# A gated MLP and a linear layer with per-sequence adapters, in split fp32: the zero matmuls around the short chunk taken out

## The chip, the cores and the metric

The kernel runs on one core of a Trainium2 chip. The time is the device time of one execution in microseconds (us); lower is better. The kernel before took 244.78 us (median of three runs, 244.57 to 245.3).

## The reference

The input x has 8 sequences of 128 tokens with 512 features. Each sequence has an index into 16 adapters for the first layer (`idx`) and one into 5 adapters for the second (`lab`).

```python
# layer 1: gated MLP, F = 1376, adapters of rank 16, scale 0.5
gate = x @ Wg.T + 0.5 * (x @ Ag[idx].T) @ Bg[idx].T
up   = x @ Wu.T + 0.5 * (x @ Au[idx].T) @ Bu[idx].T
act  = silu(gate) * up
x    = x + act @ Wd.T + 0.5 * (act @ Ad[idx].T) @ Bd[idx].T
# layer 2: linear, one adapter of rank 32 out of 5, scale 0.5
x    = x + x @ W.T + 0.5 * (x @ A[lab]) @ B.T
```

All of it is float32.

## The kernel before, in words

Everything is kept transposed: features lie on the 128 partitions and the 1024 tokens on the free axis. Each float32 operand is split into a high part (`*_hi`, a cast to fp32r on ScalarE) and the rest (`*_lo`, a subtraction on VectorE, on GpSimd for a part of the adapters' B). A product is then three matmuls, hi by hi, hi by lo and lo by hi, summed in PSUM (`product`, line 697).

The 1376 features of the MLP are cut into 11 chunks. Chunk 1 is the short one with 96 rows; its 32 free rows are given to the adapters' first step: the stationary operand of `short_chunk` (line 741) holds 96 columns of gate (or up) weights and 32 columns of the A matrices of a pair of sequences, so one set of matmuls gives the chunk's gate (or up) rows in partitions 0 to 95 of two PSUM banks and t = A x in partitions 96 to 127.

TensorE's order of work around the change is written out by hand:

1. chunk 0, gate and up (lines 773 and 697), into four banks;
2. `short_chunk` for gate, k = 0 to 3, 24 matmuls of 256 columns for two halves (n) of 512 tokens, hence 12 for each k; t_done is raised at its end. Then up, k = 0 to 2;
3. the gate adapters of chunks 0 and 1 (`gate_up_adapters`, line 716: four matmuls of 256 columns for each chunk, one for each pair of sequences), which add B t to the gate banks. They wait for the t stack, which VectorE (L597, L529) and ScalarE (L408, L409) build in SBUF from the t rows: `t_again_ready`, `t_lo_ready`, and for `b_ready` from GpSimd (L328);
4. `short_chunk` for up, k = 3, and t_done again;
5. the gate half of chunk 2 (after `silu_done` 1, since it takes the banks of chunk 0's gate), the up adapters of chunks 0 and 1 after the second t stack, the up half of chunk 2 and its adapters;
6. `step` for chunks 3 to 10: 48 matmuls of 512 columns and eight adapter matmuls for each; then the adapters' down step (L827), the down projection, the second layer and the output.

The zero matmuls: `short_chunk` has `stop=False` on all its products. After the last product of each half of the tokens (k = 3, j = 1) a matmul of the 128x32 bf16 tile `zeros` by itself (line 745) goes to 32 columns of the t rows with `stop=True`. That makes two for gate and two for up. Before the short chunk's adapters, `gate_up_adapters(short=True)` writes zeros over the 32 t rows with `start=True` (line 729), one matmul of 512 columns for each half: two for gate and two for up. In all eight. `zeros` is set by GpSimd at the start (line 331), and GpSimd and TensorE wait for it once each.

Of the kernel before, what the change touches and what calls it, by code (L numbers as in the profile page):

```python
# [1 line left out]

# [10 lines left out]
P = 128  # L32
# [3 lines left out]
HALVES = TOK // HALF  # L36
PER_HALF = HALF // P
H = 512
HC = H // P
F = 1376  # L40
FC = -(-F // P)
SHORT = F - (FC - 1) * P
RANK = 16
GROUP = 32
# [8 lines left out]
PAIRS = (FC - 1) // 2  # L53
WARM_UP = 8


def bank_of(c):

    return (6 + 2 * c) % 8


def gated_lora_mlp_then_lora_linear(nc, x_t, sequence_indices, own, w_gate_up, w_down, w_one, a_gate_up, a_down, a_one,
                                    b_gate_up, b_down, b_one, out_t):
    with ExitStack() as ctx:
        def sb(name, shape, dt):
            return ctx.enter_context(nc.sbuf_tensor(name, shape, dt))

        def sem(name):
            return ctx.enter_context(nc.semaphore(name))


        x_hi = sb("x_hi", [P, HC, TOK], F32R)
        x_lo = sb("x_lo", [P, HC, TOK], F32R)
# [9 lines left out]
        b_stack = b_stacks[0:STACK, :, :]  # L83
        a_late = sb("a_late", [P, FC * SEQS * GROUP], F32R)
        t_both = sb("t_both", [P, 2, TOK], F32R)
        t_stacks = [t_both[0:STACK, g, :] for g in range(2)]
        t_stack = t_stacks[0]
        own_sb = sb("own_sb", [GROUP, PAIR], F32)
        warm = sb("warm", [P, HALF], mybir.dt.bfloat16)
        zeros = sb("zeros", [P, GROUP], mybir.dt.bfloat16)  # L90
        silu_warm = sb("silu_warm", [1, 1], F32)
        idx_raw = sb("idx_raw", [1, 2, SEQS], I32)
        idx_wrap = sb("idx_wrap", [1, 2, SEQS], I32)
# [1 line left out]
        idx = sb("idx", [1, 2, SEQS], I32)  # L95
        psum = ctx.enter_context(nc.psum_tensor("psum", [P, 8, HALF], F32))


        silu = x_full[:, HC - 1, :]
        silu_short = x_full[0:SHORT, HC - 2, :]  # L100
        a_gu_raw = x_full[:, 0, :]
        t_full = [x_full[0:GROUP, g, :] for g in range(2)]
        a_down_raw = x_full[:, 1:3, :].rearrange("p a b -> p (a b)")[:, 0:SEQS * FC * RANK]


        short_hi, short_lo = [v[:, FC - HC:FC, :].rearrange("p k (g q c) -> p k g q c", g=2, q=PAIRS_OF_SEQS) for v in (act_hi, act_lo)]

# [2 lines left out]
        A1 = HC * SEQS * GROUP  # L110
        a_one_hl = a_late[:, 0:2 * A1].rearrange("p (k q h s r) -> p k q h s r", k=HC, q=PAIRS_OF_SEQS, h=2, s=2)
        b_one_stack = a_late[0:STACK, 2 * A1:2 * A1 + H]


        b_down_raw = b_raw[SHORT:P, :, :].rearrange("p a (b c) -> p (a b) c", c=H)
        down_short_hi = b_stacks[:, :, :].rearrange("p a (b c) -> p (a b) c", c=H)
# [6 lines left out]

        t_one = b_raw[0:GROUP, 0, :]


        x_loaded = [sem(f"x_loaded{i}") for i in range(X_PIECES)]
        w0_loaded = [sem(f"w0_loaded{k}") for k in range(HC)]
        w_loaded = [sem(f"w_loaded{s}") for s in range(2)]
# [2 lines left out]
        idx_loaded = sem("idx_loaded")  # L132
        own_loaded = sem("own_loaded")
        warm_set = sem("warm_set")
        zeros_set = sem("zeros_set")
        short_loaded = sem("short_loaded")
        a_gu_loaded = sem("a_gu_loaded")
        a_down_loaded = sem("a_down_loaded")
# [52 lines left out]

        block = ctx.enter_context(nc.Block())


        x_pieces = [[slice(0, HALF), slice(HALF, TOK)]] * 2 + [[slice(0, TOK)]] * (HC - 2)


        out_pieces = [(o, slice(n * HALF, (n + 1) * HALF)) for o in range(HC) for n in range(HALVES)]
        out_pieces[-1:] = [(HC - 1, slice(TOK - HALF, TOK - PAIR)), (HC - 1, slice(TOK - PAIR, TOK))]
# [1 line left out]
        def rows_of(f):  # L201
            return SHORT if f == 1 else P
# [7 lines left out]
        def first_banks(f):  # L210

            return psum[:, 2 * f:2 * f + 2, :], psum[:, 4 + 2 * f:6 + 2 * f, :]
# [109 lines left out]
        @block.gpsimd  # L322
        def _(pool):
            def b_lo(f, slot):

                pool.wait_ge(b_hi_ready, f + 1)
                last = b_stack[2 * GROUP:STACK, slot, :]
                nc.gpsimd.tensor_tensor(last, b_raw[2 * GROUP:STACK, slot, :], last.bitcast(F32), ALU.subtract).then_inc(b_ready, 1)  # L328

            nc.gpsimd.memset(warm[:, :], 1.0).then_inc(warm_set, 1)  # L330
            nc.gpsimd.memset(zeros[:, :], 0.0).then_inc(zeros_set, 1)

            pool.wait_ge(warm_set, 1)
            pool.wait_ge(zeros_set, 1)
            with pool.Fori(0, PAIRS) as pair:
                b_lo(2 * pair, 0)
                b_lo(2 * pair + 1, 1)
            b_lo(FC - 1, 0)


            pool.wait_ge(b_ready, FC)
            pool.wait_ge(t_down_hi_ready, 1)
            pool.wait_ge(t_down_lo_ready, 1)
            pool.wait_ge(mult_done, FC)
            for k in range(HC):
                nc.gpsimd.tensor_tensor(x_full[:, k, :], x_hi[:, k, :].bitcast(F32), x_lo[:, k, :].bitcast(F32),  # L346
                                        ALU.add).then_inc(x_full_ready, 1)
            pool.wait_ge(x_full_ready, HC)
            pool.wait_ge(b_one_hi_ready, 1)
            last = b_one_stack[2 * GROUP:STACK, :]  # L350
            nc.gpsimd.tensor_tensor(last, b_one_raw[2 * GROUP:STACK, :], last.bitcast(F32), ALU.subtract).then_inc(b_one_ready, 1)
# [39 lines left out]
        def _(act):  # L391
            piece = 2 * H // PIECES

            def hi_of_weights(loads, f, slot):
                act.wait_ge(w_loaded[slot], loads)
                nc.scalar.copy(w_hi[:, slot, :], w_raw[:, slot, :]).then_inc(w_hi_ready, 1)
# [20 lines left out]
                nc.scalar.copy(act_hi[0:rows, bass.ds(f, 1), :].rearrange("p a n -> p (a n)"),  # L417
                               banks[0:rows].rearrange("p n c -> p (n c)")).then_inc(act_hi_ready, 1)


            act.wait_ge(warm_set, 1)
            nc.scalar.activation(silu_warm[:, :], warm[0:1, 0:1], ACT.Silu).then_inc(silu_table, 1)
            i = 0
# [30 lines left out]
            def evacuate(f, s, pair_of_next):  # L454
                act.wait_ge(mult_done, f)
                activate(f, gate_banks(s))
                hi_of_act(f, up_banks(s))
                hi_of_b(pair_of_next, 1 - s)

            def step(f, s, pair_of_next):  # L460


                act.wait_ge(gate_up_done, f)
                hi_of_weights(16 * pair_of_next, f + 1, 1 - s)
                evacuate(f, s, pair_of_next)
# [225 lines left out]
        def _(pe):  # L691
# [17 lines left out]
                                              start=k == 0 and j == 0 and v is x_hi, stop=k == HC - 1 and j == 1 and v is x_lo)  # L709
                return mm  # L710

            def adapters(out, stack_of, t):

                for q in range(PAIRS_OF_SEQS):
                    n, j = divmod(q, 2)
                    mm = nc.tensor.matmul(out[:, n, j * PAIR:(j + 1) * PAIR], stack_of(q), t[:, q * PAIR:(q + 1) * PAIR],  # L716
                                          start=False, stop=j == 1)
                return mm

            def gate_up_chunk(k, s, g, out):  # L720
                cols = slice((2 * k + g) * P, (2 * k + g + 1) * P)
                return product(out, (w_hi[:, s, cols], w_lo[:, s, cols]), (x_hi[:, k, :], x_lo[:, k, :]), k == 0)

            def gate_up_adapters(f, s, g, out, short=False):
                pe.wait_ge(b_ready, f + 1)
                if short:

                    for n in range(HALVES):
                        nc.tensor.matmul(out[SHORT:P, n, :], zeros[:, :], warm[:, :], start=True, stop=False)  # L729
                adapters(out, lambda q: b_stack[:, s, (2 * q + g) * P:(2 * q + g + 1) * P], t_stacks[g]  # L730
                         ).then_inc((gate_done, gate_up_done)[g], 1)

            def short_chunk(k, g):

                for q in range(PAIRS_OF_SEQS):
                    n, j = divmod(q, 2)
                    tok = slice(q * PAIR, (q + 1) * PAIR)
                    out = first_banks(1)[g][:, n, j * PAIR:(j + 1) * PAIR]
                    for w, v in ((short_hi, x_hi), (short_hi, x_lo), (short_lo, x_hi)):

                        mm = nc.tensor.matmul(out, w[:, k, g, q, :], v[:, k, tok],  # L741
                                         start=k == 0 and j == 0 and w is short_hi and v is x_hi, stop=False)
                    if k == HC - 1 and j == 1:

                        mm = nc.tensor.matmul(out[SHORT:P, 0:GROUP], zeros[:, :], zeros[:, :], start=False, stop=True)  # L745
                return mm

            def step(f, s):
                pe.wait_ge(w_hi_ready, PIECES + f - 1)
                pe.wait_ge(w_lo_ready, PIECES + f - 1)  # L750
                pe.wait_ge(silu_done, f - 1)
                pe.wait_ge(act_lo_ready, f - 1)
                for k in range(HC):
                    for g, out in enumerate((gate_banks(s), up_banks(s))):
                        gate_up_chunk(k, s, g, out)
                for g, out in enumerate((gate_banks(s), up_banks(s))):
                    gate_up_adapters(f, s, g, out)

            pe.wait_ge(warm_set, 1)
            for i in range(WARM_UP):  # L760
                nc.tensor.matmul(psum[:, 7, :], warm[:, 0:P], warm[:, :], start=True, stop=True)


            pe.wait_ge(w_hi_ready, 1)
            for n, tok in enumerate(x_pieces[0]):
                pe.wait_ge(x_hi_ready, n + 1)
                for w, v in ((w_hi, x_hi), (w_lo, x_hi), (w_hi, x_lo)):
# [4 lines left out]
                    for g, out in enumerate(first_banks(0)):  # L772
                        nc.tensor.matmul(out[:, n, :], w[:, 0, g * P:(g + 1) * P], v[:, 0, tok],
                                         start=w is w_hi and v is x_hi, stop=False)
            for k in range(1, HC):
# [4 lines left out]
                for g, out in enumerate(first_banks(0)):  # L780
                    mm = gate_up_chunk(k, 0, g, out)
            mm.then_inc(first_products_done, 1)

            pe.wait_ge(zeros_set, 1)
            for g in range(2):
                for k in range(HC):
                    if k == 0:
# [8 lines left out]
                    mm = short_chunk(k, g)  # L796
# [18 lines left out]
                step(2 * pair, 0)  # L815
                step(2 * pair + 1, 1)
            step(FC - 1, 0)


            pe.wait_ge(a_down_lo_ready, 2)  # L820
            pe.wait_ge(act_lo_ready, FC - 1)
            for f in range(FC):
                if f == FC - 1:
                    pe.wait_ge(act_lo_ready, FC)
                for n in range(HALVES):
                    for v in (act_hi, act_lo):
                        mm = nc.tensor.matmul(t_banks[:, n, :],  # L827
                                              a_down_hl[0:rows_of(f), f, n * P:(n + 1) * P],
                                              v[0:rows_of(f), f, n * HALF:(n + 1) * HALF],
                                              start=f == 0 and v is act_hi, stop=f == FC - 1 and v is act_lo)  # L830
            mm.then_inc(t_done, 1)

            def banks(c):
                return psum[:, bank_of(c):bank_of(c) + 2, :]
# [23 lines left out]
            for c in range(HC):  # L858
                for q in range(PAIRS_OF_SEQS):
                    n, j = divmod(q, 2)  # L860
                    for w, v in ((down_short_hi, act_hi), (down_short_hi, act_lo), (down_short_lo, act_hi)):
                        mm = nc.tensor.matmul(banks(c)[:, n, j * PAIR:(j + 1) * PAIR], w[:, q, c * P:(c + 1) * P],  # L862
                                              v[:, 1, q * PAIR:(q + 1) * PAIR], start=False, stop=j == 1 and w is down_short_lo)
                mm.then_inc(down_done, 1)


            place = [(0, 0), (0, 1), (1, 1), (1, 0)]

            def one_chunk(k, o):
# [29 lines left out]
                        nc.tensor.matmul(banks(o)[:, n, :], w[:, slot, cols], v[:, k, n * HALF:(n + 1) * HALF],  # L899
                                         start=k == 0 and w is w_hi and v is x_hi, stop=False)  # L900


            pe.wait_ge(t_full_ready, 3)
            last_chunk(0, range(HC // 2))
            pe.wait_ge(b_one_ready, 1)
# [2 lines left out]
            for o in range(HC):  # L908
                for n in range(HALVES):
                    if o == HC - 1:  # L910
# [2 lines left out]
                    nc.tensor.matmul(banks(o)[:, n, :], b_one_stack[:, o * P:(o + 1) * P], t_stack[:, n * HALF:(n + 1) * HALF],  # L913
                                     start=False, stop=True).then_inc(out_done, 1)


# [48 lines left out]
```

## Time and profile before

| what | value |
|---|---|
| median of three runs (lowest, highest) | 244.78 us (244.57, 245.3) |
| span of the profiled execution | 244.4 us |
| PE (TensorE matmul) busy | 237.0 us, 97% of the span, 1148 instructions |
| PEld (weight load) busy | 197.6 us, 81% |
| DVE / ACT / POOL busy | 105.8 (43%) / 81.5 (33%) / 39.1 us (16%) |
| mean granted TensorE clock | 0.993 of full speed |

The span is the time from the first to the last instruction of the one execution that was profiled. The lowest of the three timed runs is 0.17 us above it and the median 0.38 us. PE is the matmul stream; PEld is its weight load, which overlaps PE. SPq is SyncE's queue, which issues all the DMAs.

### The profile page before, as it was taken

Reading aid. Unit: us, or ns where it says so; the run is one execution under the profiler, and the core shown is the slowest. Engines: PE = TensorE matmul, PEld = TensorE weight load, DVE = VectorE, ACT = ScalarE, POOL = GpSimd, SP = SyncE. Lnnn points to the kernel's source line nnn. Section 1 sums busy time; section 2 is a strip of 40 time slices with the busy share of each in tenths; the row PEclk is TensorE's granted clock in tenths of the full one; section 3 lists DMA queues with packets and bytes.
Section 4 is the critical chain, followed back from the end, with each engine's and each line's share of the span. In section 5 each row is a group of like instructions: output and inputs, shape, how many; then the busy total and the mean of one; then the engine's idle time right before and its main releaser. Section 6 shows DMA issues by size and latency. Waiting matters only on the chain.

```text
span 244.4 us, 3156 instructions
## 1 busy us (share of the span) xinstructions
PE 237.0 (97%) x1148; PEld 197.6 (81%) x1148; DVE 105.8 (43%) x102; ACT 81.5 (33%) x94; POOL 39.1 (16%) x22
## 2 busy tenths in 40 slices
PE   7599999999999999999999999999999999999994
PEld 3489987888888888888888888888888888988883
DVE  2584326461616161626262443843211144790263
ACT  5584346351414141414243534111111160440230
POOL 1001601230303030303030300069000002000000
PEclk9889999999999999999999999999999999999999
DMA  4985043103320332042003822024112211000017
GB/s 150 357 250 153 13 128 123 40 0 96 118 89 0 112 102 86 0 132 82 0 8 88 242 82 69 0 82 125 43 43 59 70 43 43 0 0 3 0 66 277
DMA packets 15212, 20.62 MB, mean 84 GB/s; under 512 B 2018, under 2 KB 10114, under 8 KB 15202
## 3 DMA queue, kind: packets, MB, share of 16 engines
q1 hardware_dynamic: 15202, 20.49, 27.0%
q8 instruction: 6, 0.10, 0.2%
q14 instruction: 4, 0.03, 0.0%
HBM read 18.38 MB, written 2.10 MB: 84 GB/s over the span
## 4 chain that ended last, share of the span: by engine, by line
PE 94%; DMA 2%; SPq 1%; DVE 1%; ACT 0%; issue 0%; DVEq 0%
PE psum L697 73%; PE psum L741 5%; PE psum L716 4%; PE psum L827 4%; PE psum L862 2%; PE psum L899 2%; DMA x_full<-x_t 2%; PE psum L708 2%; PE psum L913 1%; DVE x_lo L529 1%; PE psum L729 0%; SPq L243 0%; SPq L246 0%; ACT x_hi L430 0%; PE psum L745 0%
## 5 line engine op out<-in xcount | busy, mean ns | idle before, releaser
L697 PE MATMUL psum<-x_hi,w_hi 128*128 128x512 f32 x180 | 56.4, 395 | 2.6 <-DVE x_lo L529 2.6
L697 PE MATMUL psum<-x_lo,w_hi 128*128 128x512 f32 x180 | 56.2, 394 | 0.0
L697 PE MATMUL psum<-x_hi,w_lo 128*128 128x512 f32 x180 | 55.9, 392 | 0.0
L529 DVE TENSOR_TENSOR w_lo<-w_raw,w_hi 128x512 fp32r<-128x512 f32 (+2 forms) x27 | 33.4, 1243 | 47.3 <-ACT w_hi L481 30.1
L328 POOL TENSOR_TENSOR b_stacks<-b_raw,b_stacks 32x1024 fp32r<-32x1024 f32 x11 | 26.3, 2393 | 110.4 <-ACT b_stacks L400 110.4
L697 PEld LDWEIGHTS psum<-x_hi,w_hi 128*128 128x128 f32 x180 | 33.1, 190 | 9.1 <-ACT w_hi L427 3.0
L697 PEld LDWEIGHTS psum<-x_lo,w_hi 128*128 128x128 f32 x180 | 34.3, 191 | 7.4
L697 PEld LDWEIGHTS psum<-x_hi,w_lo 128*128 128x128 f32 x180 | 34.2, 190 | 7.3
L553 DVE TENSOR_TENSOR psum<-x_full,psum 128x1024 f32<-128x1024 f32 (+1 forms) x11 | 13.5, 1229 | 41.3 <-ACT x_full L413 40.8
L413 ACT ACTIVATE x_full<-psum 128x1024 f32<-128x1024 f32 x10 | 10.3, 1027 | 53.4 <-PE psum L716 53.4
L697 PE MATMUL psum<-act_lo,w_hi 128*128 (+1 forms) x80 | 24.6, 389 | 0.0
L697 PE MATMUL psum<-act_hi,w_hi 128*128 (+1 forms) x80 | 24.6, 389 | 0.0
L697 PE MATMUL psum<-act_hi,w_lo 128*128 (+1 forms) x80 | 24.6, 389 | 0.0
L558 DVE TENSOR_TENSOR act_lo<-psum,act_hi 128x1024 f32 (+2 forms) x11 | 13.4, 1224 | 11.1 <-ACT act_hi L417 11.1
L697 PEld LDWEIGHTS psum<-act_lo,w_hi 128*128 128x128 f32 x80 | 15.0, 188 | 3.1
L481 ACT CAST w_hi<-w_raw 128x512 fp32r<-128x512 f32 x10 | 6.2, 625 | 34.0 <-PE psum L697 34.0
L697 PEld LDWEIGHTS psum<-act_hi,w_lo 128*128 128x128 f32 x80 | 15.0, 188 | 3.1
L697 PEld LDWEIGHTS psum<-act_hi,w_hi 128*128 128x128 f32 x80 | 15.0, 188 | 3.1
L417 ACT CAST act_hi<-psum 128x1024 f32 (+2 forms) x11 | 11.2, 1016 | 12.7 <-DVE psum L553 12.7
L346 POOL TENSOR_TENSOR x_full<-x_hi,x_lo 128x1024 f32<-128x1024 f32 x4 | 10.3, 2593 | 23.2 <-DVE act_lo L529 23.2
L716 PEld LDWEIGHTS psum<-t_both,b_stacks 96*128 96x128 f32 x88 | 12.1, 191 | 1.6 <-issue 0.8
L716 PE MATMUL psum<-t_both,b_stacks 96*128 96x256 f32 x88 | 12.9, 285 | 0.0
(87 smaller groups left out, 244.7 us busy)
## 6 DMA issues: line engine op xcount, KB each, us to landing
w_raw<-w_gate_up SPq DMA_DIRECT2D x10, 512.0 KB, 4.2
b_raw<-b_gate_up SPq DMA_DIRECT2D x40, 96.0 KB, 2.3
w_raw<-w_down SPq DMA_DIRECT2D x11, 256.0 KB, 2.7
out_t<-x_full SPq DMA_DIRECT2D x7, 256.0 KB, 2.3
x_full<-x_t SPq DMA_DIRECT2D x4, 256.0 KB, 4.3
x_full<-x_t SPq DMA_DIRECT2D x2, 512.0 KB, 6.7
w_raw<-w_one SPq DMA_DIRECT2D x4, 256.0 KB, 3.0
x_full<-a_down SPq DMA_DIRECT2D x8, 88.0 KB, 2.0
```

Source lines behind the costliest of these rows:

```text
L328: nc.gpsimd.tensor_tensor(last, b_raw[2 * GROUP:STACK, slot, :], last.bitcast(F32), ALU.subtract).then_inc(b_ready, 1)
L346: nc.gpsimd.tensor_tensor(x_full[:, k, :], x_hi[:, k, :].bitcast(F32), x_lo[:, k, :].bitcast(F32), ALU.add).then_inc(x_full_ready, 1)
L413: nc.scalar.activation(silu, banks.rearrange("p n c -> p (n c)"), ACT.Silu).then_inc(silu_done, 1)
L417: nc.scalar.copy(act_hi[0:rows, bass.ds(f, 1), :].rearrange("p a n -> p (a n)"), banks[0:rows].rearrange("p n c -> p (n c)")).then_inc(act ...
L481: nc.scalar.copy(w_hi[:, 1, cols], w_raw[:, 1, cols]).then_inc(down_hi_ready, 1)
L529: nc.vector.tensor_tensor(out, raw, hi.bitcast(F32), ALU.subtract).then_inc(ready, 1)
L553: nc.vector.tensor_tensor(up, silu, up, ALU.mult).then_inc(mult_done, 1)
L558: nc.vector.tensor_tensor(act_lo[0:rows, at, :].rearrange("p a n -> p (a n)"), banks[0:rows].rearrange("p n c -> p (n c)"), act_hi[0:rows, ...
L697: mm = nc.tensor.matmul(out[:, n, :], w, v[:, n * HALF:(n + 1) * HALF], start=first and w is w_h and v is v_h, stop=False)
L716: mm = nc.tensor.matmul(out[:, n, j * PAIR:(j + 1) * PAIR], stack_of(q), t[:, q * PAIR:(q + 1) * PAIR], start=False, stop=j == 1)
L741: mm = nc.tensor.matmul(out, w[:, k, g, q, :], v[:, k, tok], start=k == 0 and j == 0 and w is short_hi and v is x_hi, stop=False)
L827: mm = nc.tensor.matmul(t_banks[:, n, :], a_down_hl[0:rows_of(f), f, n * P:(n + 1) * P], v[0:rows_of(f), f, n * HALF:(n + 1) * HALF], star ...
```

## The change

The four matmuls of line 745 and the four of line 729 go, and with them `zeros`, its memset and its semaphore. The last product of each half (the lo weights by the hi tokens at k = 3, j = 1) carries `stop=True` instead. The short chunk's adapters then add with `start=False` to a group that has been closed; `skip_group_check` tells the builder to let that pass. What the adapters leave in the t rows is read by nobody. The rest of the diff is empty lines.

```diff
-            def adapters(out, stack_of, t):
+            def adapters(out, stack_of, t, short):
 
                 for q in range(PAIRS_OF_SEQS):
                     n, j = divmod(q, 2)
+
                     mm = nc.tensor.matmul(out[:, n, j * PAIR:(j + 1) * PAIR], stack_of(q), t[:, q * PAIR:(q + 1) * PAIR],
-                                          start=False, stop=j == 1)
+                                          start=False, stop=j == 1, skip_group_check=short)
...
                 pe.wait_ge(b_ready, f + 1)
-                if short:
-
-                    for n in range(HALVES):
-                        nc.tensor.matmul(out[SHORT:P, n, :], zeros[:, :], warm[:, :], start=True, stop=False)
...
                         mm = nc.tensor.matmul(out, w[:, k, g, q, :], v[:, k, tok],
-                                         start=k == 0 and j == 0 and w is short_hi and v is x_hi, stop=False)
-                    if k == HC - 1 and j == 1:
-
-                        mm = nc.tensor.matmul(out[SHORT:P, 0:GROUP], zeros[:, :], zeros[:, :], start=False, stop=True)
+                                         start=k == 0 and j == 0 and w is short_hi and v is x_hi,
+                                         stop=k == HC - 1 and j == 1 and w is short_lo)
...
-            pe.wait_ge(zeros_set, 1)
...
-            nc.gpsimd.memset(zeros[:, :], 0.0).then_inc(zeros_set, 1)
...
-            pool.wait_ge(zeros_set, 1)
```

## Rows read from the trace of the kernel before

**Rows 1.** The page's 40 equal slices: busy tenths of TensorE.

```profile
PE   7599999999999999999999999999999999999994
```

**Rows 2.** The chain that ended last, in time: start us, us, what.

```profile
20.56 5.03 PE psum L741 x42
25.59 0.12 PE psum L745
25.71 0.91 PE psum L741 x6
...
26.73 4.51 PE psum L741 x36
31.24 0.48 PE psum L716 x4
31.72 0.54 PE psum L729 x2
32.26 0.67 PE psum L716 x4
...
34.67 0.12 PE psum L745
34.78 5.67 PE psum L697 x24
...
42.14 5.47 PE psum L697 x24
47.60 0.96 PE psum L716 x8
```

**Rows 3.** Timeline of TensorE around the first matmul of zeros: start us, us, instruction.

```profile
25.31 0.28 PE L741 MATMUL psum<-x_hi,act_lo 128*128 128x256 f32 x1
25.52 0.19 PE L745 MATMUL psum<-zeros 128*32 128x32 bf16 x1
25.64 0.39 PE L741 MATMUL psum<-x_hi,act_hi 128*128 128x256 f32 x1
25.86 0.28 PE L741 MATMUL psum<-x_lo,act_hi 128*128 128x256 f32 x1
```

**Rows 4.** Timeline of all engines, 23 to 35 us; in brackets the idle time before.

```profile
23.75 4.73 POOL L328 TENSOR_TENSOR b_stacks<-b_raw,b_stacks 32x1024 fp32r<-32x1024 f32 x2 [22.42 <-ACT b_stacks L400]
...
26.88 1.23 DVE L597 SCALAR_TENSOR_TENSOR x_full<-psum,own_sb 32x1024 f32<-32x1024 f32 x1 [3.98 <-PE psum L745]
...
29.23 1.22 DVE L529 TENSOR_TENSOR t_both<-x_full,t_both 32x1024 fp32r<-32x1024 f32 x1 [1.12 <-ACT t_both L408]
...
31.08 0.64 PE L716 MATMUL psum<-t_both,b_stacks 96*128 96x256 f32 x4
...
31.76 1.02 ACT L413 ACTIVATE x_full<-psum 128x1024 f32<-128x1024 f32 x1 [1.49 <-PE psum L716]
...
34.72 0.73 PE L697 MATMUL psum<-x_hi,w_hi 128*128 128x512 f32 x2
```

**Rows 5.** Timelines of SyncE's queue, VectorE, TensorE and ScalarE, 28 to 46 us.

```profile
28.72 6.30 SPq L228 DMA_DIRECT2D b_raw<-b_gate_up  x8
...
37.17 1.22 DVE L529 TENSOR_TENSOR t_both<-x_full,t_both 32x1024 fp32r<-32x1024 f32 x1 [1.12 <-ACT t_both L408]
...
40.29 0.64 PE L716 MATMUL psum<-t_both,b_stacks 96*128 96x256 f32 x4
...
40.96 1.05 ACT L400 CAST b_stacks<-b_raw 96x1024 fp32r<-96x1024 f32 x1 [1.68 <-PE psum L716]
...
43.38 2.39 DVE L558 TENSOR_TENSOR act_lo<-psum,act_hi 128x1024 fp32r<-128x1024 f32 x2
```

**Rows 6.** The page's DMA issues: count, KB each, us from issue to landing.

```profile
b_raw<-b_gate_up SPq DMA_DIRECT2D x40, 96.0 KB, 2.3
```

**Rows 7.** Stretches: length, busy us (instructions) by engine, granted clock, DMA share, GB/s.

```profile
7.90:10.50 2.60, 0.00 (x0) 0.00 (x1) 1.86 (x4) 1.80 (x4) 0.00 (x0) 1.00 1.03 402
10.50:14.20 3.70, 3.67 (x10) 2.91 (x11) 2.54 (x4) 2.93 (x4) 0.00 (x0) 0.55 1.03 347
```

More of the change, by code:

```diff
@@ L89, in gated_lora_mlp_then_lora_linear @@
         warm = sb("warm", [P, HALF], mybir.dt.bfloat16)
-        zeros = sb("zeros", [P, GROUP], mybir.dt.bfloat16)
         silu_warm = sb("silu_warm", [1, 1], F32)
@@ L134, in gated_lora_mlp_then_lora_linear @@
         warm_set = sem("warm_set")
-        zeros_set = sem("zeros_set")
         short_loaded = sem("short_loaded")
@@ L725, in gate_up_adapters @@
                 pe.wait_ge(b_ready, f + 1)
-                if short:
-                    for n in range(HALVES):
-                        nc.tensor.matmul(out[SHORT:P, n, :], zeros[:, :], warm[:, :], start=True, stop=False)
-                adapters(out, lambda q: b_stack[:, s, (2 * q + g) * P:(2 * q + g + 1) * P], t_stacks[g]
+                adapters(out, lambda q: b_stack[:, s, (2 * q + g) * P:(2 * q + g + 1) * P], t_stacks[g], short
                          ).then_inc((gate_done, gate_up_done)[g], 1)
```

## The prediction

> **What bounds the kernel now.** I read the page's slices first. TensorE is at nine tenths or more in every slice from the third to the last but one [rows 1]: it is the engine that sets the time, and the other engines are at 43% or less. The reader should then ask whether it is TensorE's own queue that counts at the place of the change, since a busy engine may still have slack there. The chain of waits, in order of time, says so: from 20.56 us on its pieces are TensorE's, each beginning where the one before ends, through all eight removed matmuls and on into the steps behind them [rows 2]. Last come the timelines around the change, for what surrounds each removed matmul [rows 3] and for how early the inputs of the next waits are there [rows 4, 5].
>
> **The four matmuls of L745.** A product of the short chunk takes 5.03 / 42 = 0.120 us in the chain [rows 2]. The first L745 has 0.12 us of its own, and the six products behind it take 0.91 us where six at the pace take 0.72: 0.12 + 0.19 = 0.31 us. The second stands ahead of 36 products with 4.51 us, at the pace 4.31: 0.12 + 0.20 = 0.32 us. The third has the pattern of the first (0.31). The fourth stands ahead of 24 matmuls of L697 with 5.67 us, where the same 24 in the next half of chunk 2, with none of L745 ahead of them, take 5.47: 0.12 + 0.20 = 0.32 us [rows 2]. Together 1.26 us.
>
> The starts show what the extra is [rows 3]. Product to product is normally 0.12 us; here the product at 25.31 us is followed by the zeros only at 25.52 (0.21), these by the next product at 25.64 (0.12), and that one by the next at 25.86 (0.22). So 0.55 us pass where two normal steps take 0.24, again 0.31. A lone narrow matmul thus costs two and a half times what the chain writes beside it, because on either side of it about 0.09 to 0.10 us go by in which the stream isn't overlapped. I take that as the cost of the change of shape and type there and back, and expect it to go with the matmul.
>
> **The four matmuls of L729.** They stand as two pairs, each between four adapter matmuls of chunk 0 and four of chunk 1. The chain has 0.48 + 0.54 + 0.67 = 1.69 us for such a group, of which there are two. In the steps behind, eight adapter matmuls stand together, gate and up, with a semaphore raised between the fours as here, and take 0.96 us [rows 2]. That is the form in which the change leaves them. Saved: 1.69 - 0.96 = 0.73 us, twice, 1.46 us.
>
> **Other edits.** The memset of zeros on GpSimd and its wait lie ahead of GpSimd's first work at 23.75 us, which begins after 22.42 us idle for ScalarE [rows 4]: nothing. TensorE's one wait for `zeros_set` was met long before: nothing. The moved stop flag is on a matmul that is there anyway, and `skip_group_check` adds no instruction. I bound the two between 0 and one matmul's step of 0.12 us for each of the four closed halves and take 0.
>
> **Do the waits behind give it back?** The first is that for the t stack, ahead of the first adapters (31.08 us). VectorE's last piece of the stack ends at 29.23 + 1.22 = 30.45 us, so TensorE comes 0.63 us after it [rows 4]. Two of L745 lie ahead of the adapters, 0.63 us: TensorE will come at 30.45. But t_done now rides on the last product instead of a matmul of zeros behind it. The zeros that raised it ended some 0.15 us ahead of 26.88; the product will end about 0.43 us earlier, since it has a tail of 0.28 us from its start [rows 3] and starts 0.71 us ahead of the old end (0.21 to the zeros, their 0.19 to the end, and 0.31 for the first L745). VectorE was idle for 3.98 us there, so L597 starts at 26.4 to 26.5 and the stack is ready near 30.0: slack 0.4 us. Were the chain not to move at all, TensorE would meet it within 0.1 us. GpSimd's two pieces of B end at 28.48 [rows 4]: met.
>
> The second is `silu_done` 1 ahead of L697 at 34.72. Silu ran 31.76 to 32.78; it follows the first four adapters and so moves forward by 0.63, to 32.15. TensorE has by then lost three of L745 and one pair of L729, which makes it 0.31 + 0.32 + 0.73 + 0.31 us earlier, and 0.21 more for what of the fourth L745 lies ahead of its start (0.33 from the last product to L697 instead of 0.12), 1.9 us in all, near 32.8 us: slack 0.65, where 1.94 were [rows 4]. The third is the second t stack: ready at 38.39, wanted at 40.29 [rows 5]. TensorE comes 1.99 earlier, at 38.30; the stack starts from a product that ends 1.8 us earlier, near 36.6: slack 1.7.
>
> Then step 3 waits for act_lo of chunk 1, 43.38 + 2.39 = 45.77 [rows 5], against 47.60 + 0.96 = 48.56 in the chain [rows 2]. That VectorE work follows the up adapters of chunk 0 and so moves by 1.99; TensorE by 2.72: slack 2.79 - 0.73 = 2.06. And the one thing that doesn't move, the loads of B for chunks 2 and 3, is issued by 28.72 + 6.30 = 35.02 and lands by 35.02 + 2.3 = 37.3 us [rows 5, 6]; ScalarE wants it at 40.96 - 1.99 = 38.97. From there on each load waits for an engine that waits for TensorE, so the whole pattern moves with it. The start of the kernel, where loads bind, is ahead of the change.
>
> **Sum.** 1.26 + 1.46 = 2.72 us, all on the path. Against the profiled execution: 244.4 - 2.72 = 241.7 us of span. The median lies 0.38 us above that span, so 242.06; I say 242.1 us, 1.1% faster.
>
> **Rivals.**
>
> A, *only the matmuls' own time goes.* The unhidden 0.09 to 0.10 us on either side would belong to something that stays, such as the turn from one PSUM half to the next. Then 4 x 0.12 + 2 x 0.54 = 1.56 us go, 243.2 us. For it: the first product of a new half might need its own start. Against: the product of an earlier k crosses the same halves within 42 products at a steady 0.120 us, and eight adapters cross them in 0.96 [rows 2].
> The row gives 0.31 us for each L745 [rows 2, 3]. The Trainium skill, "TensorE: Matmul & The Clock Gate", section "Wait — 56ns, not 53.3ns?", gives a floor of about 25 ns from start to start for a matmul of 32 columns at full clock, and 215.7 ns for one of 512. By that page the eight would be worth only 4 x 0.025 + 4 x 0.216 = 0.96 us, an estimate that ends at 243.8 us. The measured 0.12 and 0.21 us around a lone narrow matmul speak for the larger figure, as does the plain 0.54 us of a pair of L729.
>
> B, *a wait takes part of it.* The t stack or silu comes late by a few tenths: each of the two has 0.4 to 0.65 us of slack left. If both chains' handovers were 0.5 us longer than I read, some 0.1 us would be given back, 242.2; if the first t chain slipped by a whole adapter group (0.96 us), about 0.5, 242.6.
>
> C, *slower: the new order makes TensorE idle and its clock falls.* After the 2.60 us idle from 7.90 to 10.50 us, the next 3.70 us ran at a granted clock of 0.55 instead of 1.00 [rows 7], that is at 1.2 GHz for most of it, a loss of 0.45 x 3.70 = 1.7 us. Were the wait ahead of the first adapters as long, 2.6 + 1.7 = 4.3 us would stand against 2.72, 246.4 us. It decides where that wait exceeds 1.0 us with a fall of the clock, or 2.72 us without one. Against: the slack there is 0.4 us, and the t chain from 26.88 to 30.45 would have to take 3.6 + 1.4 us for it.
>
> D, *no change.* The chain's pieces are modelled ends; if the removed matmuls were hidden, in fact, behind weight loads, nothing would move, 244.8 us. The starts, which are not modelled, are 0.31 us further apart at each [rows 3], which speaks against it.
>
> **How the numbers follow.** The forecast 0.82, with a range of its own of 241.7 to 242.5 (the spread of the three runs, 244.57 to 245.3, moved by 2.72, is 241.85 to 242.58). A 0.07, B beyond 0.2 us 0.05, D 0.04, C 0.02. 0.3% is 0.73 us, about what a measurement of this kernel can tell from no change, so faster is anything under 244.05: forecast, A and B, 0.94. Same is D, 0.04, slower C, 0.02. The range: down to 241.4, since the early stretch at clock 0.55 holds 1.7 us that may fall out somewhat differently, and up to 243.2 to hold A.
>
> **What would show it.** 1140 matmuls where 1148 were. Both adapter groups as x8 with 0.96 us in the chain. L741 x84 ahead of the first adapters without a piece of another line, at 0.120 us each. L597 at 26.4 and 33.0 us, step 3 at 45.8 instead of 48.56, and the steps behind it as long as before. A gap on either side that stayed, at the place where L745 stood, would show A; idle time of PE with a releaser at L716 or L697 near 30.5 or 32.8 B; a granted clock under 1.00 past 20 us C. The prediction is wrong if step 3 starts less than 2.2 us earlier, or if the gain at step 3 isn't there at the end.

## The result and the profile after

In the first comparison the changed kernel took 241.62 us (median of four, 241.5 to 241.75) against 244.68 us before (four, 244.41 to 245.3). The ratio is 0.9857, 95% interval 0.9828 to 0.9886. The forecast was 242.1 us with a range from 241.4 to 243.2, so the median lies inside it; the ratio, put on the 244.78 us of the prediction, gives 241.3, just below the range. Two later comparisons of the same kernel gave 0.9905 (0.9872 to 0.9938) and 0.9892 (0.9858 to 0.9926). Over all 16 timed executions of it the median is 242.18, over 90 of the kernel before 244.67: 2.5 us, 1.0%.

The changed kernel's line numbers are others: L662 is the product (L697 before), L703 the short chunk (L741), L682 the adapters (L716), L494 VectorE's subtraction (L529), L562 its reading of t (L597), L298 GpSimd's piece of B (L328). Its span is 239.7 us, with 233.7 us of PE busy in 1140 matmuls. The chain that ended last, in order of time (start us, us, what):

```profile
10.19 8.45 PE psum L662 x36
18.64 10.07 PE psum L703 x84
28.71 0.96 PE psum L682 x8
29.67 1.44 PE psum L703 x12
31.11 5.47 PE psum L662 x24
36.58 0.96 PE psum L682 x8
37.54 5.47 PE psum L662 x24
43.01 0.96 PE psum L682 x8
43.97 10.91 PE psum L662 x48
```

The pieces of [rows 2] have joined up: 84 products of the short chunk in 10.07 us (0.120 each), both adapter groups at 0.96, and the 24 products behind the last of the short chunk at 5.47 instead of 5.67. From the entry of the short chunk to step 3 it is 43.97 - 18.64 = 25.33 us; before it was 48.56 - 20.56 = 28.00. That is 2.67 us, and the sum in the prediction was 2.72.

But the spans differ by 4.7 us. Another 1.92 us lie ahead of the change: the short chunk is entered at 18.64 instead of 20.56 (the last 0.1 us lies behind step 3). Stretch 10.5 to 14.2 us of the changed kernel (length, busy us and instructions by engine, granted clock, DMA share, GB/s):

```profile
10.50:14.20 3.70, 3.70 (x18) 3.02 (x17) 2.67 (x3) 3.08 (x4) 0.00 (x0) 1.00 1.04 341
```

18 matmuls at a clock of 1.00, where the profiled execution of before had 10 at 0.55 [rows 7]. None of the diff runs there. And each timed execution lies about 1.8 us above its own span, in both kernels (1.73 to 1.85). So the profiled execution of before, with its span of 244.4, was one of about 246.2 us, an estimate: not the median, but near the top of what this kernel shows (246.62).

### The profile page after: what moved, and what is told of

Read it like the earlier page. It is cut to its first block, busy times and chain, and to the rows that moved or that the text cites. A ratio compares the mean times of both kernels' runs of the same rounds, so it can differ in the third digit from the quotient of the medians.

```text
span 239.7 us, 3138 instructions
## 1 busy us (share of the span) xinstructions
PE 233.7 (97%) x1140; PEld 196.0 (82%) x1140; DVE 105.9 (44%) x102; ACT 81.2 (34%) x94; POOL 39.0 (16%) x21
## 4 chain that ended last, share of the span: by engine, by line
PE 94%; DMA 2%; SPq 1%; DVE 1%; ACT 0%; issue 0%; DVEq 0%
PE psum L662 74%; PE psum L703 5%; PE psum L682 4%; PE psum L784 4%; PE psum L819 2%; PE psum L855 2%; DMA x_full<-x_t 2%; PE psum L673 2%; PE psum L868 1%; DVE x_lo L494 1%; SPq L213 0%; SPq L216 0%; ACT x_hi L396 0%; DVE x_full L653 0%; SPq L218 0%
## 5 line engine op out<-in xcount | busy, mean ns | idle before, releaser
L662 PE MATMUL psum<-x_hi,w_hi 128*128 128x512 f32 x180 | 55.7, 391 | 1.7 <-DVE x_lo L494 1.7
L662 PE MATMUL psum<-x_lo,w_hi 128*128 128x512 f32 x180 | 55.5, 390 | 0.0
L662 PE MATMUL psum<-x_hi,w_lo 128*128 128x512 f32 x180 | 55.5, 389 | 0.0
L494 DVE TENSOR_TENSOR w_lo<-w_raw,w_hi 128x512 fp32r<-128x512 f32 (+2 forms) x27 | 33.4, 1243 | 44.9 <-ACT w_hi L446 30.2
L298 POOL TENSOR_TENSOR b_stacks<-b_raw,b_stacks 32x1024 fp32r<-32x1024 f32 x11 | 26.2, 2389 | 105.9 <-ACT b_stacks L367 105.9
L662 PEld LDWEIGHTS psum<-x_lo,w_hi 128*128 128x128 f32 x180 | 33.8, 188 | 7.2
L662 PEld LDWEIGHTS psum<-x_hi,w_lo 128*128 128x128 f32 x180 | 33.8, 188 | 7.1
L662 PEld LDWEIGHTS psum<-x_hi,w_hi 128*128 128x128 f32 x180 | 32.8, 188 | 8.0 <-ACT w_hi L393 2.0
L662 PE MATMUL psum<-act_lo,w_hi 128*128 (+1 forms) x80 | 24.6, 389 | 0.0
L662 PE MATMUL psum<-act_hi,w_lo 128*128 (+1 forms) x80 | 24.6, 389 | 0.0
L662 PE MATMUL psum<-act_hi,w_hi 128*128 (+1 forms) x80 | 24.6, 389 | 0.0
L662 PEld LDWEIGHTS psum<-act_hi,w_lo 128*128 128x128 f32 x80 | 15.0, 188 | 3.1
L662 PEld LDWEIGHTS psum<-act_hi,w_hi 128*128 128x128 f32 x80 | 15.0, 188 | 3.1
L662 PEld LDWEIGHTS psum<-act_lo,w_hi 128*128 128x128 f32 x80 | 15.0, 188 | 3.1
L682 PEld LDWEIGHTS psum<-t_both,b_stacks 96*128 96x128 f32 x88 | 12.0, 191 | 0.8
L367 ACT CAST b_stacks<-b_raw 96x1024 fp32r<-96x1024 f32 x11 | 11.4, 1049 | 3.1 <-DMA b_raw<-b_gate_up 1.6
```

Of the source, the lines that this page charges most:

```text
L367: nc.scalar.copy(b_stack[:, slot, :], b_raw[0:STACK, slot, :]).then_inc(b_hi_ready, 1)
L494: nc.vector.tensor_tensor(out, raw, hi.bitcast(F32), ALU.subtract).then_inc(ready, 1)
L662: mm = nc.tensor.matmul(out[:, n, :], w, v[:, n * HALF:(n + 1) * HALF], start=first and w is w_h and v is v_h, stop=False)
```

## The experiments

**Does the start differ from execution to execution, or with the program?** The changed kernel again:

> The changed kernel once more, many rounds. From the entry of the short chunk (first L703) to the start of step 3 it takes 25.33 us against 28.00 in the profiled execution of before: 2.67 us, as forecast (2.72). The other 1.92 us between the two profiles lie ahead of the change, where the profile of before had the clock at 0.55 from 10.5 to 14.2 us. Theory S (the start differs from execution to execution of either kernel): the medians differ by 2.7 us plus or minus some tenths, ratio 0.987 to 0.991, and some executions of before show a mean clock of 0.99 and others 1.0. Theory P (the changed program enters the start in another state each time): the ratio is 0.984 to 0.986, and before shows 0.993 in all executions.

Measured: 242.56 us (241.89 to 243.43), ratio 0.9905. Before had 21 executions on the same chip: 17 with a mean clock of 0.998 to 1.0, median 244.82, and four with 0.991 or 0.992, median 245.86. The changed kernel shows 0.993 in one of six, with the highest time, 243.43. So theory S holds as far as both kernels have the slower start now and then. The mean clock doesn't catch every slow execution, though: of 72 executions of before, over all comparisons, with 0.998 to 1.0, six took 245.65 to 246.04 us. And the changed kernel's times now spread over 1.5 us, and its profile has something that the forecast did not. Its chain:

```profile
18.76 10.07 PE psum L703 x84
28.83 0.36 issue
29.18 1.19 PE psum L682 x8
```

TensorE stands still for 0.36 us ahead of the first adapters, and their group takes 1.19 instead of 0.96: from entry to step 3 25.90 us, 0.57 more than in the first profile. The timelines of that place (start us, us, instruction, idle time before it), a1_again first:

```profile
23.24 4.76 POOL L298 TENSOR_TENSOR b_stacks<-b_raw,b_stacks 32x1024 fp32r<-32x1024 f32 x2 [21.98 <-ACT b_stacks L367]
...
27.00 2.08 DVE L494 TENSOR_TENSOR t_both<-x_full,t_both 32x1024 fp32r<-32x1024 f32 x1 [1.11 <-ACT t_both L375]
...
29.18 1.19 PE L682 MATMUL psum<-t_both,b_stacks 96*128 96x256 f32 x8 [0.36 <-issue]
```

and the first profile of the changed kernel:

```profile
22.43 4.75 POOL L298 TENSOR_TENSOR b_stacks<-b_raw,b_stacks 32x1024 fp32r<-32x1024 f32 x2 [21.17 <-ACT b_stacks L367]
...
26.88 1.38 DVE L494 TENSOR_TENSOR t_both<-x_full,t_both 32x1024 fp32r<-32x1024 f32 x1 [1.11 <-ACT t_both L375]
...
28.55 1.12 PE L682 MATMUL psum<-t_both,b_stacks 96*128 96x256 f32 x8
```

VectorE's piece of the t stack, 1.22 us by itself [rows 4], takes 2.08 and 1.38. In both it ends 1.08 us behind GpSimd's subtraction: 29.08 against 23.24 + 4.76 = 28.00, and 28.26 against 27.18. Since it needs 1.22 us once it runs, it looks as if it were held until GpSimd is nearly done. The trace of before shows the same thing in every later step that has the pair. Of the first of these pairs, I had not read the two rows together:

```profile
52.54 2.40 POOL L328 TENSOR_TENSOR b_stacks<-b_raw,b_stacks 32x1024 fp32r<-32x1024 f32 x1 [8.05 <-ACT b_stacks L400]
53.44 2.58 DVE L529 TENSOR_TENSOR w_lo<-w_raw,w_hi 128x1024 fp32r<-128x1024 f32 x1 [0.67 <-ACT w_hi L396]
```

The subtraction of 128x1024, elsewhere 1.23 us, takes 2.58 and ends at 56.02, again 1.08 us behind GpSimd's 54.94. A subtraction of half the length, 128x512, ends 0.55 us behind (170.63 + 1.39 against 171.47, before). L597 (L562 in the changed kernel), which reads PSUM and one tile of SBUF, runs in full under GpSimd's work and still takes 1.23 us [rows 4]. The Trainium skill, "VectorE: DVE Perf Modes", section "Two Vector instructions with no wait between them", says that a Vector instruction with two SBUF inputs reads the second through an interface that it shares with GpSimd; the rows agree, as only the two-input subtractions are held.

**Filling TensorE's idle time.** Ahead of the waits for k = 1 in both kernels:

```diff
+            for i in range(FILL):     # FILL = 8
+                nc.tensor.matmul(psum[:, 7, :], warm[:, 0:P], warm[:, :], start=True, stop=True)
             for k in range(1, HC):
                 pe.wait_ge(w_hi_ready, k + 1)
```

> Before, with eight further bf16 matmuls of 512 columns into a bank not yet used, put where TensorE idled from 7.9 to 10.5 us. If the idle time there is what let the clock fall, the stretch from 10.5 to 14.2 us runs at 1.00, the span is 244.4 - 1.9 = 242.5 us, and the spread of the times shrinks. If the clock fell for another reason, the dip stays.

> The changed kernel with the same eight matmuls in the same place. Theory S: against a2_before_fill it is 2.7 us faster (2.6 to 2.8), since both now run the start at full clock, and against the changed kernel without them it is the same within 0.3 us. Theory P: some other part of the start stays different between a2 and a3, and they lie 3.3 us or more apart.

Measured: 245.75 us for a2, ratio 1.0033 (1.0011 to 1.0054), and 242.82 for a3. None of their 18 executions has a mean clock under 0.998. But a2 is slower, where a span of 242.5 us was expected and 244.4 came. The TensorE timeline of a2 shows where the profiled execution lost it:

```profile
5.51 1.19 PE L774 MATMUL psum<-x_hi,w_hi 128*128 128x512 f32 x2 [0.59 <-ACT x_hi L431]
6.50 1.05 PE L774 MATMUL psum<-x_hi,w_lo 128*128 128x512 f32 x2
7.35 1.05 PE L774 MATMUL psum<-x_lo,w_hi 128*128 128x512 f32 x2
...
10.53 1.90 PE L777 MATMUL psum<-warm 128*128 128x512 bf16 x8
12.08 0.81 PE L698 MATMUL psum<-x_hi,w_hi 128*128 128x512 f32 x2
```

In this execution the first products came 0.6 us late and ran at 0.85 us for two (6.50 to 7.35), about half the full rate, until near 10 us; so did those of a3. The fill then stood on the path with its 1.5 us. That the fill brought the slow first products about isn't shown: they stand ahead of it. The granted clock reads 1.00 in this stretch all the same, so here that column is no witness; the time from one matmul's start to the next is. As a remedy the fill fails. As a comparison it stands: the two medians are 2.93 us apart (expected 2.6 to 2.8), and both profiles, which enter the short chunk late (20.64 and 20.92), take 28.00 and 25.33 us from there to step 3, 2.67 us as in the first pair. Where the entry is late, the whole sum arrives.

**What each part is worth.** The matmuls were put back into the changed kernel, with `skip_group_check`. The four of L745, one behind the last product of each half:

```diff
+                    if k == HC - 1 and j == 1:
+                        mm = nc.tensor.matmul(out[SHORT:P, 0:GROUP], zeros[:, :], zeros[:, :],
+                                              start=False, stop=True, skip_group_check=True)
```

> The changed kernel with only the four matmuls of the 128x32 zeros put back behind the last product of each half. Theory by the starts: +0.31 us each, +1.26 us in all from the entry of the short chunk to step 3. Rival A (own time only): +0.12 us each, +0.48 us. By 0.19 us each, the length of its row, it would be +0.76.

The chain of a4_back745, then its timeline:

```profile
18.69 5.03 PE psum L707 x42
...
29.37 0.48 issue
29.85 1.18 PE psum L686 x8
...
45.94 10.91 PE psum L666 x48
```

```profile
26.28 2.39 POOL L300 TENSOR_TENSOR b_stacks<-b_raw,b_stacks 32x1024 fp32r<-32x1024 f32 x1
27.35 2.39 DVE L498 TENSOR_TENSOR t_both<-x_full,t_both 32x1024 fp32r<-32x1024 f32 x1 [1.12 <-ACT t_both L379]
```

From 18.69 to 45.94 it is 27.25 us, 1.92 over 25.33. Of these 0.48 are the wait and 0.22 the longer adapter group behind it (VectorE ends at 29.74, 1.07 behind GpSimd's 28.67); 1.22 are the four matmuls. The forecast had 1.26, rival A 0.48. Up to the first adapters this kernel is the kernel before, so that one too can be held up there, when GpSimd ends as late as here. The time is 243.21 us, ratio 0.9932 (0.9905 to 0.9959).

The pairs of L729 back, with `start=True, stop=True`:

> The changed kernel with only the four zero matmuls of 512 columns put back ahead of the short chunk's adapters. Forecast's step: +0.73 us for each pair, +1.46 us in all. Rival A (own time only): +0.54 us for each pair, +1.08. With a4_back745 the two parts should add up to 2.7 us.

```profile
20.60 10.07 PE psum L710 x84
30.67 0.48 PE psum L686 x4
31.15 0.54 PE psum L698 x2
31.68 0.67 PE psum L686 x4
...
47.37 10.91 PE psum L666 x48
```

47.37 - 20.60 = 26.77 us, 1.44 over 25.33; forecast 1.46, rival A 1.08. The parts add up to 2.66. The times, median 244.46 from 242.47 to 245.61 (ratio 0.9982), don't show it: five of the 12 executions had the slower start.

**What makes the narrow matmul dear.** Twice in a row; with a stationary operand of 128 columns, so that it writes 32 columns of all partitions; and that with zeros in fp32r (all three by the changed kernel):

```diff
-  nc.tensor.matmul(out[SHORT:P, 0:GROUP], zeros[:, :], zeros[:, :], ...)          # a4_back745, shortened
+  nc.tensor.matmul(out[:, 0:GROUP], zeros[:, :], zeros[:, 0:GROUP], ...)     # zeros [128, 128], bf16 or fp32r
```

> Each of the four narrow zero matmuls put back twice in a row. If the price is a turn of shape or type on both sides of a run of them, the second of each pair costs only its own step, 0.03 to 0.12 us, and the four pairs cost 1.4 to 1.75 us together. If each such matmul pays the whole price by itself, they cost 8 x 0.31 = 2.5 us.

> As a4_back745, but the stationary operand is zeros of 128x128 in bf16, so that the matmul writes 32 columns of all 128 partitions. If the 32-wide shape makes the surroundings dear, the surplus of about 0.19 us at each goes and the four cost 4 x 0.03 to 0.12 = 0.1 to 0.5 us. If it is the change of type between fp32r and bf16, or any short matmul, they still cost about 1.2 us.

> As b3_back745wide with the zeros in fp32r, the type of the stream around them. If the change of type is the price, this costs 0.1 to 0.5 us for all four where b3 costs 1.2. If the 128x128 weight load of about 0.19 us that a matmul of 32 columns can't cover is the price, it costs like b3, 0.4 to 1.2 us. The zeros are made by a cast on ScalarE near 2 us, ahead of its first wait for a load.

TensorE's timelines: b2_back745x2,

```profile
23.29 0.28 PE L707 MATMUL psum<-x_hi,act_lo 128*128 128x256 f32 x1
23.50 0.19 PE L711 MATMUL psum<-zeros 128*32 128x32 bf16 x1
23.54 0.18 PE L712 MATMUL psum<-zeros 128*32 128x32 bf16 x1
23.64 0.39 PE L707 MATMUL psum<-x_hi,act_hi 128*128 128x256 f32 x1
23.86 0.28 PE L707 MATMUL psum<-x_lo,act_hi 128*128 128x256 f32 x1
```

b3_back745wide,

```profile
22.87 0.28 PE L707 MATMUL psum<-x_hi,act_lo 128*128 128x256 f32 x1
22.99 0.19 PE L711 MATMUL psum<-zeros 128*128 128x32 bf16 x1
23.03 0.36 PE L707 MATMUL psum<-x_hi,act_hi 128*128 128x256 f32 x1
23.23 0.28 PE L707 MATMUL psum<-x_lo,act_hi 128*128 128x256 f32 x1
```

b4_back745fp32r:

```profile
25.07 0.28 PE L711 MATMUL psum<-x_hi,act_lo 128*128 128x256 f32 x1
25.18 0.18 PE L715 MATMUL psum<-zeros_r 128*128 128x32 f32 x1
25.21 0.36 PE L711 MATMUL psum<-x_hi,act_hi 128*128 128x256 f32 x1
25.42 0.28 PE L711 MATMUL psum<-x_lo,act_hi 128*128 128x256 f32 x1
```

Two normal steps are 0.24 us. Around one narrow matmul 0.55 us pass [rows 3], around two in a row 0.57; around a wide one 0.36 in bf16 and 0.35 in fp32r. So the second narrow one costs next to nothing, the 32-column stationary operand (with its 32 output partitions) costs 0.19 us for the way in and back, and the remaining 0.12 are the price of a short matmul of either type; what makes them up isn't shown. The type of the data does nothing there, which I had counted in. The Trainium skill, "TensorEngine Tiling (Array Packing)", section "Key Properties", states that a change of tiling mode drains the engine; the rows agree, with 0.19 us for two changes.

The whole way from entry to step 3 says the same of all four places, without the wait at the t stack and the longer adapter group behind it (0.66 us in b2_back745x2, 0.75 in b3_back745wide, none in b4_back745fp32r): 1.34 us over 25.33 for the four pairs, a little under the 1.4 to 1.75 expected, 0.47 for the four wide ones in bf16 and 0.43 in fp32r. The times were 243.04, 242.67 and 242.85 us, too close for such differences.

**The wait at the t stack, and a version without it.** The kernel before and the changed kernel once more, unchanged:

> The kernel before, unchanged, for a profile of an execution whose start runs at full clock (mean clock 0.998 to 1.0, as in about four of five), and for more times. Theory W (in such executions VectorE's piece of the t stack waits for GpSimd and holds TensorE up, in the kernel before too): the entry of the short chunk is at 18.1 to 18.8 us, L529 of the t stack ends 1.07 us behind GpSimd's second piece of B, at 28.3 to 29.8, and TensorE, which gets to the first adapters at about 29.2, idles 0 to 0.6 us. Rival R (it hits the changed kernel alone): L529 takes 1.22 us and TensorE doesn't idle.

> The changed kernel in the same rounds. Where the start is at full clock TensorE gets to the first adapters near 28.5 us, 0.63 earlier than before, and idles where GpSimd ends behind 27.4. Theory W: 0.9905 to 0.9915 of c1, 2.1 to 2.4 us, because part of the 0.63 us of the first two L745 is given back to that wait. Without it 2.7 us, 0.989.

c1_before, two pieces of its chain, then its timeline:

```profile
18.66 5.03 PE psum L741 x42
...
46.67 10.91 PE psum L697 x48
```

```profile
22.75 4.75 POOL L328 TENSOR_TENSOR b_stacks<-b_raw,b_stacks 32x1024 fp32r<-32x1024 f32 x2 [21.42 <-ACT b_stacks L400]
...
27.32 1.25 DVE L529 TENSOR_TENSOR t_both<-x_full,t_both 32x1024 fp32r<-32x1024 f32 x1 [1.12 <-ACT t_both L408]
...
29.18 0.64 PE L716 MATMUL psum<-t_both,b_stacks 96*128 96x256 f32 x4
```

This is the kernel before with a full-clock start, 244.34 us (244.17 to 245.4) over 12 executions: in the profiled one entry at 18.66, step 3 at 46.67, so 28.01 us, and a span of 242.5. The t stack ends at 28.57, still 1.07 behind GpSimd's 27.50, but TensorE comes only 0.6 us after that and doesn't idle: here theory W's idle time of before was zero, the two L745 ahead of the adapters (0.63 us) were the slack. In the changed kernel TensorE comes at 28.4 to 28.7, and whether it waits depends on GpSimd's end: 27.18 in the first profile and 27.15 in c2_after (no wait; entry to step 3 in 25.33 us in both), 28.00 in a1_again (0.57 us lost). GpSimd starts behind ScalarE's cast of B, and the cast behind the landing of its loads; GpSimd's start lay between 22.40 and 24.13 us in the profiles. c2_after took 242.36 us (241.37 to 243.31), ratio 0.9892 to the executions of before that were timed beside it. Against c1, on which the expectations rested, it is 1.98 us or 0.992: nearer to theory W (2.1 to 2.4) than to the whole sum, and a little past it, though its profiled execution, one of the fastest, had no wait. The medians alone don't decide it.

Then both kernels with GpSimd's second piece taken over by VectorE behind the t stack, and chunk 1's gate adapters moved behind the last short_chunk:

```diff
-            with pool.Fori(0, PAIRS) as pair:
+            b_lo(0, 0)
+            with pool.Fori(1, PAIRS) as pair:
...
             t_of_short(0)
+            dve.wait_ge(b_hi_ready, 2)
+            dve.wait_ge(b_ready, 1)
+            last_b = b_stack[2 * GROUP:STACK, 1, :]
+            nc.vector.tensor_tensor(last_b, b_raw[2 * GROUP:STACK, 1, :], last_b.bitcast(F32), ALU.subtract).then_inc(b_ready, 1)
...
-                        for f in range(2):
-                            gate_up_adapters(f, f, 0, first_banks(f)[0], short=f == 1)
+                        gate_up_adapters(0, 0, 0, first_banks(0)[0])
                     mm = short_chunk(k, g)
                 mm.then_inc(t_done, 1)
+            gate_up_adapters(1, 1, 0, first_banks(1)[0], short=True)
```

> The kernel before, with chunk 1's first piece of B subtracted on VectorE right behind the first t stack instead of on GpSimd ahead of it, and chunk 1's gate adapters moved behind the last short_chunk, where they are wanted 1.4 us later. GpSimd then runs 2.4 us there instead of 4.75. Theory W: L529 of the t stack takes 1.22 us and TensorE doesn't idle ahead of the first adapters; 0 to 0.5 us faster than c1 in executions with a full-clock start, no change in the others. If the wait at the adapters had another cause (the arrival of the loads of B, a semaphore), it stays.

> The changed kernel with the same move. Theory W: no idle time ahead of the first adapters and eight adapters' worth of 0.96 us, about 0.6 us less from the entry to step 3 than a1_again (25.90), so 25.3; the median 0.2 to 0.6 us below c2, 241.6 to 242.2. Against c3 2.6 to 2.8 us, the whole sum, since neither of the two idles there. Rival: the loads of B for chunks 2 and 3, issued 1.5 us later, hold up the adapters of chunk 2, and the gain is lost there.

c4_after_moved, timeline:

```profile
22.83 2.40 POOL L298 TENSOR_TENSOR b_stacks<-b_raw,b_stacks 32x1024 fp32r<-32x1024 f32 x1 [21.56 <-ACT b_stacks L368]
...
26.80 1.22 DVE L495 TENSOR_TENSOR t_both<-x_full,t_both 32x1024 fp32r<-32x1024 f32 x1 [1.11 <-ACT t_both L376]
28.05 1.22 DVE L573 TENSOR_TENSOR b_stacks<-b_raw,b_stacks 32x1024 fp32r<-32x1024 f32 x1
28.47 0.64 PE L687 MATMUL psum<-t_both,b_stacks 96*128 96x256 f32 x4
```

GpSimd is done at 25.23, the t stack takes its 1.22 us and ends at 28.02, and TensorE doesn't wait. Entry to step 3 is 43.89 - 18.56 = 25.33 us. The loads of B for chunks 2 and 3 are issued 2 us later than in c2_after (29.50 against 27.38), and no adapter waits for them. c4 took 241.49 us (five executions, 241.39 to 242.03), ratio 0.9857 (0.9826 to 0.9889) to before, against 242.36 for c2, timed beside it. It has the lowest median of all that were run, but its interval overlaps that of c2, so the profile shows the wait gone and the times make a gain over the changed kernel likely, not certain. c3_before_moved took 244.23 us, ratio 0.9981 (0.9955 to 1.0007): no gain clear of noise, with 0 to 0.5 us expected. c4 against c3 is 2.74 us by the medians, but four of c3's 12 executions had the slower start; by those at full clock it is 2.52 (244.01). The expectation was 2.6 to 2.8; the move itself took part of the difference, for in c3 one L745 now stands directly ahead of a pair of L729 and seems to share its turn of shape, and c3 takes 46.39 - 18.67 = 27.72 us from entry to step 3 where before takes 28.01, so that the two profiles differ by 2.39 us there.

## Why the prediction was right or wrong

- **L745, 1.26 us:** right, 1.22 by putting them back. The turn of shape makes 0.19 of each 0.31 us; that the type had a part in it was wrong.
- **L729, 1.46 us:** right, 1.44. Rival A, which kept the surroundings, falls, and so does 0.96 us for all eight, the estimate from the floor of 25 ns: the eight cost 2.66 us. That floor is in the Trainium skill, "TensorE: Matmul & The Clock Gate", section "Wait — 56ns, not 53.3ns?"; the second of two narrow matmuls in a row, 0.02 to 0.04 us, agrees with it, a lone one does not come near it.
- **The start, put at nothing as "ahead of the change":** this step failed, and it is the one by which the first comparison came out below the range. The start is nearly the same work in both kernels, but its length differs from execution to execution: the entry of the short chunk lay between 18.12 and 20.60 us in the profiles without the fill, and single executions of the changed kernel between 241.37 and 243.43. The lower end of the range allowed 0.7 us for it. The first comparison fell on four executions of 241.50 to 241.75, near the bottom of that spread, so its ratio asks for 3.5 us where the change is worth 2.66. Of the 12 later executions two were as low, so this was most likely the draw of the executions; why four in a row were so low stays open. That the median over all, 242.18, lies 0.1 from the forecast is partly luck too.
- **"The median lies 0.38 us above that span":** wrong as a reading. A span was set beside times, where the execution's own time would have been about 1.8 us more. It drops out of the sum, as 244.4 + 0.38 is the median of before again; but it hid that the execution from which all slacks were read was one with the slower start, which 14 in 86 of before have.
- **Slack of 0.4 us at the first adapters, "met":** this step failed too, the other way: it takes time back. The slack held only for the late start, in which VectorE comes to its piece when GpSimd is done (29.23 against 28.48 [rows 4]). In the usual, earlier start TensorE's chain comes forward by about 1.9 us and GpSimd's piece, tied to a DMA, by at most 1.4 us; VectorE's subtraction then falls under it and is held. Rival B had the place and the size (0.1 to 0.5 us; measured 0 to 0.57 in the changed kernel's profiles) with a chance of 0.05, and gave as its cause a longer handover, not the hold. This is a likely reason that over all runs 2.5 us came and not 2.7, but it is not shown: a median difference of 0.2 us is within what the start alone does, and the kernel before can be held there too, though it has 0.63 us more in hand.
- **The later waits** (silu, second t stack, act_lo, the loads for chunks 2 and 3): right; no profile of the changed kernel has TensorE idle there, and the steps from step 3 on are as long as before.
- **C and D:** neither came. Past 20 us no profile of the changed kernel shows TensorE below full rate.

Open: what decides whether the clock falls in the start. TensorE's idle time ahead of k = 1, in the profiles without the fill, was 2.6 and 2.7 us in two profiles in which it fell (before, b1_back729) and 1.3 to 2.1 us in seven in which it did not; at 2.3 us it fell once (b4) and stayed up twice (a1, c3).

## What to carry to other kernels

Before reading slacks from a profiled execution, set it beside the timed ones by its own time and by what its start did; a slack that holds in one kind of start may not be there in the usual one. When matmuls are taken out of TensorE's stream, count the time from the start of the product ahead to that of the second one behind, since the change of shape is paid on both sides of a narrow one, and check which waits behind them were met only because of those tenths. Before calling a wait met, look for a GpSimd instruction beside the VectorE one that ends it, and for rows of that VectorE line that are longer than its usual.

## What the runs showed of the hardware

- VectorE's subtraction of two SBUF tiles (32x1024 or 128x1024), 1.22 to 1.23 us alone, is held while GpSimd runs its own: it ended 1.06 to 1.10 us behind GpSimd wherever the two overlapped by 0.18 us or more, and took 1.25 to 2.59 us. With GpSimd's piece moved away it took 1.22 again.
- A matmul with a 32-column stationary operand between 128-column ones costs 0.31 us; a second right behind it 0.02 to 0.04; the same 32 columns of output with 128-column weights 0.12, in bf16 or fp32r.
- Filling idle time of TensorE at the start with matmuls of ones gained nothing: 245.75 us against 244.84. In the two profiles with the fill the first products, ahead of it, ran at half rate until near 10 us, for a reason that isn't shown, and the fill came on top.
